# Summing pairs of fields: eight fields by 16 inner values where it was four fields by 32

### What is the reference?

```python
# x: 2048 x 32 fields x 64, kernel: 64 (o) x 496 pairs x 64 (i)
row, col = np.triu_indices(32, k=1)
p = x[:, row]
q = x[:, col]
out = jnp.einsum('bni,oni,bno->bn', p, kernel, q)   # 2048 x 496
```

### Which lines change?

Per batch half, 20 quads (two of each of ten movers) are replaced by 20 "oct" jobs in ten pairs. An oct job has a mover against eight partner fields and 32 inner values, 16 to a half; the two jobs of a pair together cover the 64. Each oct job's halves are added by GpSimd; then an accumulating DMA adds the first job's result to the second's, and TensorE sums the pair once, with eight partners on the partitions. The number of chunks stays at 496 and sums go from 136 to 116. Each batch half of an oct pair has two multiplier tiles of its own for every group of eight fields, so 12 more loads of 1024 KB. Of the 72 quads left in the run, those at odd positions have one chunk multiplied by GpSimd (36; 27 before), and those from the fourth on are added by DMA (35; 34 before). Multipliers have four buffers instead of three, assigned by which comes free first, and `prod0` has eight instead of nine. Loads are issued in order of need at the start, weights six jobs ahead instead of eight, and the first sums come earlier than six jobs behind.

```diff
@@ -12,13 +12,14 @@
 CH = 512
 XT = FIELDS // 2
 TBUF = 3
-P0BUF = 9
+P0BUF = 8
 P1BUF = 5
 WBUF = 8
-MBUF = 3
+MBUF = 4
 PLACES = 16
...
@@ -27,20 +28,35 @@
 
 
 
+
+
+OCTS = {3: (2, 5, 8, 10, 11), 2: (2, 5, 7), 1: (1, 3), 0: ()}
 DIAG = [(12, 13, 14, 15), (8, 9, 10, 11), (4, 5, 6, 7), (0, 1, 2, 3)]
 PLAIN = [("pair", 7), ("diag", 0), ("pair", 6), ("diag", 1), ("pair", 5), ("pair", 4), ("diag", 2), ("pair", 3),
          ("pair", 2), ("diag", 3), ("pair", 1), ("pair", 0)]
+PLAIN_AGAIN = PLAIN[:5] + [PLAIN[6], PLAIN[5]] + PLAIN[7:]
 
 
 def jobs_in_order(b):
 
-    quads = [("quad", g, k) for g in range(FIELDS // 4 - 1, 0, -1)
-             for k in (range(2 * g) if b == 0 else range(2 * g - 1, -1, -1))]
-    spread = len(PLAIN) if b == 0 else len(PLAIN) - 1
+    items = []
+    for p in sorted(OCTS, reverse=True):
+        octs = OCTS[p] if b == 0 else OCTS[p][::-1]
+        quads = []
+        for g in (2 * p + 1, 2 * p):
+            ks = [k for k in range(2 * g) if k not in octs]
+            quads += [[("quad", g, k)] for k in (ks if b == 0 else ks[::-1])]
+
+        at = [(i + 1) * len(quads) // (len(octs) + b) for i in range(len(octs))]
+        for n, quad in enumerate(quads, 1):
+            items.append(quad)
+            items += [[("oct", (p, s), octs[i]) for s in range(2)] for i in range(len(octs)) if at[i] == n]
+    plain = PLAIN if b == 0 else PLAIN_AGAIN
+    spread = len(plain) - b
     out = []
-    for n, job in enumerate(quads, 1):
-        out.append(job)
-        out += [PLAIN[i] for i in range(len(PLAIN)) if min((i + 1) * len(quads) // spread, len(quads)) == n]
+    for n, item in enumerate(items, 1):
+        out += item
+        out += [plain[i] for i in range(len(plain)) if min((i + 1) * len(items) // spread, len(items)) == n]
     return out
...
+
+def takes_a_merge(m):
+    return HALVES[m][0][0] == "oct" and HALVES[m][0][1][1] == 1
+
+
+
+SUMMED = [m for m in range(NH) if not merged_into_next(m)]
+PLACE_OF = {}
+group, place = 0, 0
+for m in SUMMED:
+    width = 2 if takes_a_merge(m) else 1
+    if place + width > PLACES:
+        group, place = group + 1, 0
+    PLACE_OF[m] = (group, place)
+    place += width
+GROUPS_OF_SUMS = group + 1
+
+
...
-
-
-
-DMA_ADDS = {m for n, m in enumerate(QUADS) if n >= 8 and n % 3 == 1}
-GPSIMD_MULTIPLIES = {m for n, m in enumerate(QUADS) if n >= 4 and n % 4 == 0}
+def split_before(m):
+    return sum(q < m for q in SPLIT)
+
+
+
+
+DMA_ADDS = {m for n, m in enumerate(QUADS) if n >= 3 and n % 2 == 1}
+GPSIMD_MULTIPLIES = {m for n, m in enumerate(QUADS) if n % 2 == 1}
 
...
@@ -122,6 +171,17 @@
     return [m for m in range(NH) if HALVES[m][0][0] != "pair" and multiplier_of(m) == i]
 
 
+
+SLOT_OF, NUMBER_OF, BEFORE = [], [], []
+occupants = [[] for _ in range(MBUF)]
+for i in range(len(MULTIPLIERS)):
+    slot = min(range(MBUF), key=lambda s: halves_with_multiplier(occupants[s][-1])[-1] if occupants[s] else s - MBUF)
+    SLOT_OF.append(slot)
+    NUMBER_OF.append(len(occupants[slot]))
+    BEFORE.append(occupants[slot][-1] if occupants[slot] else None)
+    occupants[slot].append(i)
+
+
 def halves_with_mover(k, b):
     return [m for m in range(NH) if HALVES[m][1] == b and k in movers_of(HALVES[m][0])]
 
...
@@ -135,26 +195,27 @@
 
     out = []
     for m in range(1, NH):
-        out.append((m - WBUF, m, ("weights", m)))
+        out.append((m - WLEAD, m, ("weights", m)))
     for k in range(XT):
         for b in range(2):
             if (k, b) == (0, 0):
                 continue
             users = halves_with_mover(k, b) + ([half_with_pair_multiplier(k, b)] if k % 2 else [])
-            free = -1
+            free = 0
             if b:
                 free = max(halves_with_mover(k, 0) + ([half_with_pair_multiplier(k, 0)] if k % 2 else []))
             out.append((max(free, min(users) - LEAD), min(users), ("x", k, b)))
     for i in range(1, len(MULTIPLIERS)):
-        free = halves_with_multiplier(i - MBUF)[-1] if i >= MBUF else -1
+        free = halves_with_multiplier(BEFORE[i])[-1] if BEFORE[i] is not None else 0
         need = halves_with_multiplier(i)[0]
         out.append((max(free, need - LEAD), need, ("multiplier", i)))
-    return [what for _, _, what in sorted(out)]
+
+    return [what for _, _, what in sorted((max(when, 0), need, what) for when, need, what in out)]
 
 
 def lag_of(m):
 
-    return min(SUM_LAG, max(1, (NH - 1 - m) // 2 + 1))
+    return min(SUM_LAG, m + 2, max(1, (NH - 1 - m) // 2 + 1))
...
                     act.wait_ge(sums_copied[row], group + 1)
                     act.dma_start(out[group, row], sums[:, row, :]).then_inc(sums_stored[row], 16)
 
+
+            act.wait_ge(ones_ready, 5)
+            for f in range(8):
+                rows = slice(16 * f, 16 * f + 16)
+                act.dma_start(ones_oct[rows, 28 + f % 4:29 + f % 4], ones_pair[rows, 30:31]).then_inc(ones_oct_ready, 16)
+
...
                         pool.wait_ge(taken, gpsimd_before(i + 1))
                         nc.gpsimd.tensor_tensor(into[:, c], into[:, c], multiplier(m, h, c),
                                                 ALU.mult).then_inc(multiplied, 1)
-                if job[0] == "quad":
+                if split(m):
 
                     end = chunks_before(m + 1)
                     pool.wait_ge(prod_ready, dve_before(end))
                     if gpsimd_before(end) > gpsimd_before(end - 4):
                         pool.wait_ge(multiplied, gpsimd_before(end))
-                    buf = quads_before(m) % P1BUF
+                    buf = split_before(m) % P1BUF
                     total = into.rearrange("p c a n -> p (c a n)")
                     other = prod1[:, buf].rearrange("p c a n -> p (c a n)")
                     if m in DMA_ADDS:
                         pool.dma_start(total, other, accum_op=ALU.add).then_inc(dma_added[buf], 16)
                     else:
                         nc.gpsimd.tensor_tensor(total, total, other, ALU.add).then_inc(added, 1)
+                if takes_a_merge(m):
+
+                    pool.wait_ge(added, gpsimd_adds_before(m + 1))
+                    first = prod0[:, (m - 1) % P0BUF].rearrange("p c a n -> p (c a n)")
+                    pool.dma_start(total, first, accum_op=ALU.add).then_inc(merged[MERGES.index(m) % 2], 16)
...
@@ -407,41 +484,48 @@
 
             def sum_half(m):
                 job, _ = HALVES[m]
-                group, place = m // PLACES, m % PLACES
+                group, place = PLACE_OF[m]
                 if place == 0 and group:
 
                     for row in range(2):
                         pe.wait_ge(sums_copied[row], group)
                 if job[0] == "quad":
                     wait_for_add(m)
-                    ones = ones_quad
+                    ones = ones_quad[:, 30 - 2 * place:62 - 2 * place]
+                elif job[0] == "oct":
+                    if m == MERGES[0]:
+                        pe.wait_ge(ones_oct_ready, 16 * 8)
+
+                    pe.wait_ge(merged[MERGES.index(m) % 2], 16 * (MERGES.index(m) // 2 + 1))
+                    ones = ones_oct[:, 28 - 2 * place:60 - 2 * place]
                 else:
                     end = chunks_before(m + 1)
                     pe.wait_ge(prod_ready, dve_before(end))
                     if gpsimd_before(end) > gpsimd_before(end - 2):
                         pe.wait_ge(multiplied, gpsimd_before(end))
-                    ones = ones_pair
-                end = place == PLACES - 1 or m == NH - 1
+                    ones = ones_pair[:, 30 - 2 * place:62 - 2 * place]
+                end = m == SUMMED[summed_through(group) - 1]
                 for row in range(2):
                     for q in range(4):
                         last = nc.tensor.matmul(rps[32 * q:32 * q + 32, row, :],
-                                                ones[E * row:E * row + E, 30 - 2 * place:62 - 2 * place],
+                                                ones[E * row:E * row + E, :],
                                                 prod0[E * row:E * row + E, m % P0BUF, q // 2, q % 2, :],
                                                 start=place == 0, stop=end)
                 last.then_inc(half_summed, 1)
 
             pe.wait_ge(ones_ready, 5)
+
 
 
             seen = {(0, 0)}
             summed = 0
             for m in range(NH):
                 half(m)
-                while summed < m and summed + lag_of(summed) <= m:
-                    sum_half(summed)
+                while SUMMED[summed] < m and SUMMED[summed] + lag_of(SUMMED[summed]) <= m:
+                    sum_half(SUMMED[summed])
                     summed += 1
-            while summed < NH:
...
@@ -504,6 +592,14 @@
                     for h in range(2):
                         at = 128 * h + 32 * q
                         w[n, row, :, at:at + 32] = by_in[p][:, 32 * h:32 * h + 32]
+            elif job[0] == "oct":
+                p, s = job[1]
+                for f in range(8):
```

(97 more changed lines are left out.)

### What does the profiler show before the change?

The page is one execution under the profiler, slowest core; times in us unless marked ns, Lnnn a source line. Parts: engine busy times, 40 slices in busy tenths (PEclk is TensorE's granted clock), DMA queues, the critical chain, the costliest instruction groups (busy, mean ns, idle before and its releaser), DMA issues.

```text
span 573.4 us, 21496 instructions
## 1 busy us (share of the span) xinstructions
PE 557.7 (97%) x10112; PEld 193.4 (34%) x10112; DVE 536.8 (94%) x470; ACT 39.2 (7%) x45; POOL 451.2 (79%) x150
## 2 busy tenths in 40 slices
PE   4999999999999999999999999999999999999987
PEld 1123333333333433333333333333333333333332
DVE  3999999999999999999998999999999999999975
ACT  0000001000010001000000000100010000100000
POOL 1899879859777798688878779597777977779593
PEclk9999999999999999999999999999999999999999
DMA  8953464845764555859998856664577466674632
GB/s 278 404 191 107 97 174 93 236 103 149 183 159 94 162 155 123 206 138 303 314 283 241 233 115 170 150 171 104 107 199 194 106 140 145 164 214 110 159 77 74
DMA packets 38201, 97.87 MB, mean 171 GB/s; under 512 B 3936, under 2 KB 21344, under 8 KB 33760
## 3 DMA queue, kind: packets, MB, share of 16 engines
q0 software_dynamic: 4896, 35.65, 32.3%
q1 hardware_dynamic: 30768, 56.37, 28.6%
q10 hardware_dynamic: 2448, 4.46, 2.1%
HBM read 56.10 MB, written 4.72 MB: 106 GB/s over the span
## 4 chain that ended last, share of the span: by engine, by line
PE 95%; DVE 2%; DMA 1%; SPq 1%; issue 1%; ACT 0%
PE tps L360 72%; PE rps L427 20%; PE tps L368 2%; DVE prod L461 2%; DMA xs<-x_t 1%; SPq L244 1%; SPq L267 0%; SPq L266 0%; DVE sums L466 0%; ACT sums L291 0%
## 5 line engine op out<-in xcount | busy, mean ns | idle before, releaser
L461 DVE TENSOR_TENSOR prod<-tps,mult 128x1024 f32<-128x1024 f32 x437 | 499.6, 1215 | 30.3 <-PE tps L360 29.5
L360 PE MATMUL tps<-xs,weights 64*32 64x512 f32 x7680 | 452.9, 592 | 8.9 <-DMA xs<-x_t 7.4
L347 POOL TENSOR_TENSOR prod<-prod 128x2048 f32<-128x2048 f32 x78 | 357.1, 4591 | 94.4 <-DVE prod L461 92.4
L360 PEld LDWEIGHTS tps<-xs,weights 64*32 64x32 f32 x7680 | 144.2, 106 | 288.9 <-DVE prod L461 146.1
L427 PE MATMUL rps<-prod,ones_quad 64*32 64x512 f32 x1792 | 120.3, 589 | 1.9 <-issue 1.8
L333 POOL TENSOR_TENSOR prod<-prod,mult 128x1024 f32<-128x1024 f32 x27 | 66.2, 2453 | 4.6 <-ACT prod L301 4.6
L301 ACT ACTIVATE prod<-tps 128x1024 f32<-128x1024 f32 x27 | 27.7, 1026 | 443.7 <-PE tps L360 443.7
L427 PEld LDWEIGHTS rps<-prod,ones_quad 64*32 64x32 f32 x1792 | 36.4, 107 | 62.7 <-issue 59.7
L345 POOL DMA_DIRECT2D prod<-prod x34 | 29.9, 878 | 15.7 <-DVE prod L461 13.0
L461 DVE TENSOR_TENSOR prod<-tps,xs 128x1024 f32<-128x1024 f32 x32 | 37.6, 1215 | 2.0 <-PE tps L360 2.0
L427 PE MATMUL rps<-prod,ones_pair 64*32 64x512 f32 x384 | 26.6, 590 | 1.0 <-issue 1.0
(11 more groups left out here) (3 smaller groups left out, 0.3 us busy)
## 6 DMA issues: line engine op xcount, KB each, us to landing
prod<-prod POOLq DMA_DIRECT2D x34, 1024.0 KB, 8.7
mult<-x_multipliers SPq DMA_DIRECT2D x21, 1024.0 KB, 7.7
xs<-x_t SPq DMA_DIRECT2D x31, 512.0 KB, 8.5
weights<-w_t SPq DMA_DIRECT2D x112, 128.0 KB, 4.8
sums_t<-sums ACTq DMA_DIRECT2D x17, 256.0 KB, 5.3
weights<-w_t SPq DMA_DIRECT2D x24, 64.0 KB, 5.1
mult<-x_multipliers SPq DMA_DIRECT2D x4, 256.0 KB, 4.8
xs<-x_t SPq DMA_DIRECT2D x2, 256.0 KB, 4.0
```

The source lines that it names most:

```text
L347: nc.gpsimd.tensor_tensor(total, total, other, ALU.add).then_inc(added, 1)
L360: last = nc.tensor.matmul(tps[32 * q:32 * q + 32, buf, row, :], weights[E * row:E * row + E, slot, at:at + 32], x_part(row, k, c), start=T ...
L461: nc.vector.tensor_tensor(into, tps[:, i % TBUF], multiplier(m, h, c), ALU.mult).then_inc(prod_ready, 1)
```

### How fast was the old version?

| | before |
|---|---|
| time, median of 3 runs | 576.13 us (574.29 to 577.12) |
| time of the profiled execution | 575.23 us |
| span of the profiled execution | 573.4 us |
| TensorE matmul (PE) busy | 557.7 us, 97% |
| VectorE (DVE) busy | 536.8 us, 94%, 470 instructions |
| GpSimd (POOL) busy | 451.2 us, 79% |
| ScalarE (ACT) busy | 39.2 us, 7% |
| DMA moved | 97.87 MB, mean 171 GB/s |
| accumulating DMA of 1024 KB, issue to landing, median | 8.7 us |
| chain of waits that ended last | PE 95%, DVE 2% |

### What was predicted before the run?

The prediction took TensorE and VectorE to share the limit, with the gain bounded by VectorE at about 10 us plus smoother alternation and earlier first sums. 526 + 14 + 18 gave a span near 558 us, time 560 us, range 549 to 574.

### Faster or slower?

New time over old: 1.0275, so slower.

The changed kernel takes 591.68 us (median of 4 runs, 589.88 to 593.31) beside 575.88 us for the kernel before: a ratio of 1.0275, with a 95% interval of 1.0244 to 1.0307. The profiled execution took 589.88 us, and its span is 588.1 us.

What follows compares the result with a forecast made beforehand.

Steps and rivals of the forecast that it cites:

- the ends of the run: Before VectorE's first product and after its last: about 14 us of the span.
- the mismatch between jobs: Oct pairs bound by VectorE (9.15 us against 7.7), helped quads around them by TensorE: 18 us of idle time.
- TensorE's own work falls by 17 us, VectorE's by 10: 20 sums at 0.86 us leave TensorE, nine products at 1.143 us leave VectorE; each is left near 526 us.
- 526 us of VectorE: VectorE's work after the change, from 537 us busy less about 10 us for nine products.
- GpSimd keeps up: GpSimd gets a few multiplies and 21 DMA issues more; its 4.59 us adds stay at about 78.
- The DMA engines would be over 85% full: Accumulating DMAs go from 34 to 55; with them and twelve more loads, over 85% full by packet time.
- The case of late merges: Merges land late, oct sums hold TensorE a microsecond or more, buffer reuse waits: near 582 us; slower by over 0.5%: 0.12.

### Why was the prediction wrong?

The forecast was 560 us, from 549 to 574; the kernel took 591.68 us. The step that failed is the idle time of VectorE in the sum. It took 14 us for the ends of the run, which measured 19.1, and 18 us for the mismatch between jobs, with nothing for waits on loads; that part measured 40.2.

**The main cause of the outcome is the 20 merging DMAs**, each of which adds the result of the first job of an oct pair to that of the second. With them left out (TensorE then waits for GpSimd's add instead, and the first jobs are missing from the result) the kernel took 577.29 us, 14.4 us less, and about the time of the kernel before (575.88 us). They do not hold up the sums they were made for: TensorE sat idle 0.0 us ahead of its oct sums, and as a product buffer of this kernel comes free by the order of TensorE's work alone, none was held up either. They crowd the DMA engines, which around the switch of the batch half (225 to 325 us) also reload movers and multipliers. There the weights, 128 KB each, landed 15.9 us after issue (7.0 before), TensorE waited for them for 9.8 us, and ten chunks, about 11 us, were lost. Without the merges they landed after 12.4 us, which the rest of the change costs, but TensorE waited for none, and 1424 records of products (sixteen are a chunk) ran in that stretch beside 1426 before.

The Trainium skill, page "DMA: Bandwidth & Descriptors", section "Issuing engines are not separate DMA queues", says that transfers started by different engines run on the same 16 DMA engines and interleave. The traces agree: SyncE's weights landed after 11.3 us, as the median of the run, with GpSimd's merging transfers in and after 8.2 us with these left out; in the kernel before it was 4.8 us.

**The second cause is the end of the run, 5.8 us.** With the last quad added by GpSimd and none of its chunks multiplied there, the kernel took 585.91 us. The prediction allowed "about 14 us before the first product and after the last"; the changed kernel's first product began at 6.70 us and the last ended 12.4 us before the span did, 19.1 us in all. That part could have been read from the diff: the last quad is at an odd position, which sends it to GpSimd's multiply and to the DMA, and the landing of such a DMA (8.7 us in the page before) has nothing to hide behind at the end.

Step by step:

- *TensorE's own work falls by 17 us, VectorE's by 10.* Nearly right: VectorE's busy time fell by 8.0 us (536.8 to 528.8). And that work taken from TensorE would not show in full was right: putting the 20 sums back, without the merges, cost 2.0 us and not 17.
- *526 us of VectorE, 14 us of ends and 18 us of mismatch.* This sum failed. VectorE's idle time was to be 32 us and is 59.3 us: 19.1 us at the ends and 40.2 us between. In the kernel before it was 12.2 and 24.4, so the 18 us were set below what stood there already, from no row. Without the merges the part between is 27.7 us (573.7 us of span less 527.8 busy and 18.2 at the ends). So of the 22.2 us by which 18 fell short 12.5 go with the merges, and 9.7 are there without them, which no run explains. The sum had no term for waits on loads, though in the kernel before the stretch from 225 to 325 us already showed the DMA engines 0.86 busy.
- *The mismatch.* Even where nothing waited for a DMA the pace hardly rose, 0.4% and 0.7% more chunks in 150 and 200 us. In the first of these stretches VectorE was 96.9% busy before and 96.0% after (145.3 and 144.1 us), so the 8 us it saved were in part given back as idle time. I took oct pairs at VectorE's pace against quads with a chunk on GpSimd at TensorE's as the reason. A run that moved 20 of GpSimd's chunks into the oct pairs gained 3.6 us, hardly clear of the spread, where that called for 10 to 15, so what holds the last 4% of VectorE is open.
- *GpSimd keeps up.* It held: 486.8 us busy of 588.1, and its adds took 4.65 us each.
- *The DMA engines would be over 85% full.* Right: the queues together show 86.2%. What followed from it failed. The case of late merges was priced at 582 us and given a chance of 0.12, with the merges and the reuse of buffers as the ones that suffer; neither held anything up. I did not ask which transfer has the least slack. That was the weights, whose lead the same change cut from eight jobs to six. With the lead put back alone the kernel took 584.14 us: TensorE waited for no weights, though around the switch they landed as late (15.6 us). These 7.5 us are part of the 14.4 us and not a third cause, as without the merges the lead of six is enough. Most of the rest of the 14.4 is still lost there: 1331 records against 1424 without the merges, six chunks; one late multiplier tile held VectorE for 3.04 us.

With both the lead and the end put right the kernel took 580.13 us, still 1.0093 (1.0065 to 1.0122) of the time before (575.10 us as the median of that series). What the change gains beside its costs is small: 577.29 us without the merges still holds the late end, so about 571.5 us is an estimate with both put right (577.29 - 5.8), 4.4 us under the kernel before, where 16 were forecast. No run tried it. By this account the 15.8 us by which the kernel is slower are 14.4 and 5.8 us of costs less 4.4 us of gain.

### What carries over to other kernels?

Work moved from a compute engine to accumulating DMAs was paid here by the loads that share the DMA engines, and in the stretch where the loads are densest, not in the mean; look there for the transfer with the shortest lead. Before pricing removed work, ask whether the engine that loses it sets the pace: 17 us of sums were worth 2 us, with VectorE about 96% busy beside them. A rule by position (every odd job) should be read at the last position too, where nothing is left to hide a landing.

### What did the runs show of the hardware that was not expected?

A wait of TensorE can cost more than its own length. After the 4.38 us wait for weights at 297.1 us, 64 matmuls took 5.20 us where 3.64 us is usual. The windows around it (the window and its length, PE, PEld, DVE, ACT and POOL busy us, TensorE's granted clock, DMA share, GB/s):

```profile
290.00:297.00 7.00, 2.63 (x48) 0.50 (x32) 3.49 (x3) 1.15 (x2) 6.71 (x2) 0.99 1.03 268
297.00:302.10 5.10, 5.00 (x64) 1.42 (x72) 2.61 (x3) 0.00 (x0) 0.88 (x1) 0.68 1.07 394
302.10:309.00 6.90, 5.35 (x104) 1.39 (x88) 6.72 (x6) 0.00 (x0) 4.64 (x2) 1.00 1.01 278
```

The granted clock is 0.68 as a mean of the 5.1 us behind the wait, and full (2.4 GHz) again after it; the slow matmuls of that stretch take up to 1059 ns where 589 is usual. In the kernel before, whose longest wait of TensorE from 20 to 560 us was 1.81 us, the clock stayed at 1.00 in every 10 us of that time. Not every wait was followed by a fall: after the one of 2.22 us at 309.67 us 32 matmuls took 2.92 us where 1.93 us is usual, but in the run with the lead and the end put right the 64 matmuls that followed waits of 2.51 and 1.45 us took 3.67 us at a clock of 1.00. So the length of the wait alone does not decide it. At the end of the changed kernel, after 5.22 us of waiting for the last quad's DMA, the granted clock is low again, 0.59 from 580.9 to 584.2 us, and part of the late end is the slow sums:

```profile
580.95 3.22 PE L510 MATMUL rps<-prod,ones_pair 64*32 64x512 f32 x32
```

In the kernel before the same 32 took 1.95 us.
